# A fused four-layer token mixer: one pair of products earlier, the state's transfers one step later, and its last quarter on DVE

**Profiler page.** How to read it: one execution, slowest core, us unless ns; L and a number is a source line. 1 busy time by engine, 2 the same in 40 slices (tenths; PEclk the granted TensorE clock), 3 DMA queues, 4 the chain that set the end, 5 groups by cost and what they waited for, 6 DMA issues and landing times. The chain is left out here.

```text
span 4444.8 us, 41912 instructions
## 1 busy us (share of the span) xinstructions
PE 3111.0 (70%) x12866; PEld 2258.6 (51%) x12866; DVE 3348.8 (75%) x3164; ACT 1574.4 (35%) x2921; POOL 1915.9 (43%) x1134
## 2 busy tenths in 40 slices
PE   7767765664868869879869779769759167555564
PEld 5545554443646647657647557547637144223232
DVE  6999999249886886886886886886887924565564
ACT  5545543045444345444344444444434400000000
POOL 0000000028686676677677677677667830000000
PEclk9888887776989989989889889879879577555555
DMA  7455452443568568468469469458547337999999
GB/s 305 181 237 214 184 242 121 129 140 89 137 189 225 134 179 229 130 192 231 125 180 242 128 180 245 128 170 239 132 141 207 85 103 286 423 423 423 423 423 397
DMA packets 246093, 954.51 MB, mean 215 GB/s; under 512 B 15552, under 2 KB 85696, under 8 KB 237712
## 3 DMA queue, kind: packets, MB, share of 16 engines
q1 hardware_dynamic: 175264, 649.95, 40.0%
q0 software_dynamic: 36848, 151.38, 17.0%
q10 hardware_dynamic: 33792, 151.00, 8.2%
HBM read 635.83 MB, written 184.32 MB: 185 GB/s over the span
## 5 line engine op out<-in xcount | busy, mean ns | idle before, releaser
L1295 DVE TENSOR_TENSOR_SCAN st<-dA,work_ps 128x1152 f32<-128x1152 f32 x384 | 980.8, 2554 | 234.9 <-ACT dA L1095 110.2
L899 PE MATMUL mm_ps<-us,wring 128*128 128x288 f32 x3072 | 784.9, 413 | 331.8 <-DVE us L296 322.2
L818 POOL TENSOR_TENSOR st<-st,bc 128x1152 f32<-128x1152 f32 x288 | 784.2, 2723 | 360.5 <-DVE st L1295 360.5
L1095 ACT ACTIVATE dA<-xr,neg_a 128x256 f32<-128x256 f32 x1536 | 652.6, 500 | 665.6 <-DVE st L1295 617.5
L899 PEld LDWEIGHTS mm_ps<-us,wring 128*128 128x128 f32 x3072 | 592.6, 194 | 506.1 <-DVE us L296 226.7
L899 PE MATMUL mm_ps<-hid,wring 128*128 128x288 f32 x2304 | 631.0, 437 | 140.0 <-DVE us L1247 63.4
L401 PE MATMUL sums<-xb,st_con 128*128 128x288 f32 x2048 | 531.9, 425 | 207.8 <-DMA xb<-x_dram 207.8
L899 PEld LDWEIGHTS mm_ps<-hid,wring 128*128 128x128 f32 x2304 | 474.2, 207 | 294.5 <-issue 124.4
L401 PEld LDWEIGHTS sums<-xb,st_con 128*128 128x128 f32 x2048 | 407.9, 200 | 331.4 <-issue 214.1
L1486 DVE TENSOR_TENSOR xa<-xa,acc 128x1152 f32<-128x1152 f32 x256 | 336.6, 1351 | 273.0 <-DMA xa<-x_dram 258.8
L1440 PE MATMUL acc<-ap_spread,turned 9*128 9x288 f32 x2048 | 323.5, 737 | 299.7 <-DVE xa L1486 275.8
(11 more groups left out here) (164 smaller groups left out, 3971.7 us busy)
## 6 DMA issues: line engine op xcount, KB each, us to landing
xb<-x_dram SPq DMA_DIRECT2D x64, 2304.0 KB, 14.2
xa<-x_dram SPq DMA_DIRECT2D x64, 2304.0 KB, 49.3
out_dram<-xa ACTq DMA_DIRECT2D x64, 2304.0 KB, 31.1
wring<-outw_dram SPq DMA_DIRECT2D x128, 768.0 KB, 5.9
wring<-inp_dram SPq DMA_DIRECT2D x96, 768.0 KB, 5.0
xr<-st POOLq DMA_DIRECT2D x96, 576.0 KB, 5.7
wring<-pe_dram SPq DMA_DIRECT2D x64, 768.0 KB, 5.2
odd<-st POOLq DMA_DIRECT2D x80, 576.0 KB, 5.1
```

The lines of the kernel that those rows point to most:

```text
L818: pool.tensor_tensor(to, v, bc[:, STATE + q * NS:STATE + (q + 1) * NS, :], ALU.mult).then_inc(weighted, 1)
L899: ins = pe.matmul(mm_ps[:, k, 0:TOK], lhs(n), rhs(n), start=(n == 0), stop=(not plus and n == ksteps - 1))
L1095: ins = act.activation(v, d, func, bias=bias, scale=neg_a[:, h, a:a + 1])
L1295: dve.tensor_tensor_scan(st[:, n % NST, :], dA[:, n % NDA, :], drive_ps, 0.0, ALU.mult, ALU.add).then_inc(scanned, 1)
```

**Old kernel.**

| | before |
|---|---|
| measured, median of 3 | 4443.29 us |
| profiled execution | 4446.52 us, span 4444.8 us |
| mean granted TensorE clock | 0.806 |
| PE busy | 3111.0 us (70%) |
| DVE busy | 3348.8 us (75%) |
| ACT busy | 1574.4 us (35%) |
| POOL (GpSimd) busy | 1915.9 us (43%) |
| DMA mean | 215 GB/s |

**Computes.**

```python
xp = x.reshape(B, C, 3, H // 3, 3, W // 3).mean(axis=(3, 5))   # 9 tokens of 2048
tok = xp.reshape(B, C, 9).transpose(0, 2, 1) @ pe_w + pe_b      # 768
h = layernorm(tok) * ln_g + ln_b
xs, z = split(h @ in_w)                                         # 1536 each
xc = silu(depthwise_conv3(xs) + conv_b)
d_r, Bp, Cp = split(xc @ xproj_w)                               # 48, 16, 16
delta = softplus(d_r @ dtproj_w + dtproj_b)
s = exp(delta * A) * s + delta * Bp * xc                        # scan over the 9 tokens
y = (s * Cp).sum(-1) + xc * D_param
out = (y * silu(z)) @ out_w                                     # 2048, resized to 24 x 12
```

**Change tried.** The second pair of z products goes from step 5 to step 3. GpSimd's accumulating DMA for a quarter comes one step later, and with it the squares and sums, except for the last quarter: DVE adds that one by two instructions (R, then P), in step 20, and its squares and sums keep their steps. SP still stores a quarter at the old step, and its loads of P and R follow the moved sums.

```diff
-STATE_STEP = [BACK_STEP[c * JC + JC - 1] + COPY_LAG for c in range(CHUNKS)]
-CHUNK_STEP = [n + 2 for n in STATE_STEP]
+COPIED_STEP = [BACK_STEP[c * JC + JC - 1] + COPY_LAG for c in range(CHUNKS)]
+STATE_STEP = [n + 1 for n in COPIED_STEP]
+CHUNK_STEP = [n + 2 - (c == CHUNKS - 1) for c, n in enumerate(STATE_STEP)]
 SUM_STEP = [n + 1 for n in CHUNK_STEP]
...
-Z_STEP = [n for n in (0, 5, 13, GN_STEP + 1, LN_STEP, IN_STEP[-1] + 1) for _ in range(2)]
+Z_STEP = [n for n in (0, 3, 13, GN_STEP + 1, LN_STEP, IN_STEP[-1] + 1) for _ in range(2)]
...
+    def added_state(t, c):
+
+        if c == CHUNKS - 1:
+            return last_added, 2 * t.s
+        per = CHUNKS // 2 - c % 2
+        return pr_added[c % 2], ((t.s - 1) * per + c // 2 + 1) * 16
...
-                    if ("store", c) not in done and step >= STATE_STEP[c]:
+                    if ("store", c) not in done and step >= COPIED_STEP[c]:
...
-                    if ("s", c) not in done and step > STATE_STEP[c]:
+                    if ("s", c) not in done and step > COPIED_STEP[c]:
...
-                                after(pr_added[c % 2], uses)
+                                after(*added_state(t, c))
...
-                        for c in on(n, STATE_STEP):
+                        for c in on(n, STATE_STEP[:-1]):
                             add_state(t, 1 - t.h, c)
...
+                if t.back is not None and n == STATE_STEP[-1]:
+
+                    c = CHUNKS - 1
+                    for j in range(c * JC, (c + 1) * JC):
+                        k, uses = t.bank("out", j)
+                        dve.wait_ge(mm_free[k], FREE + uses + 1)
+                    dve.wait_ge(pr_full[c % 2], (s * (CHUNKS // 2) + c // 2 + 1) * 32)
+                    for v in (ldr[c % 2], xy[:, h, c * CHUNK:(c + 1) * CHUNK]):
+                        dve.tensor_tensor(v, v, lds[:, c % 2, :], ALU.add).then_inc(last_added, 1)
```

More of the change, by code:

```diff
@@ L572, in layers @@
     s_stored = [sem(f"s_stored{i}") for i in range(2)]
-    pr_added = [sem(f"pr_added{i}") for i in range(2)]
+    pr_added, last_added = [sem(f"pr_added{i}") for i in range(2)], sem("last_added")
     bc_stored = sem("bc_stored")
@@ L968, in norm_sums @@
                     if t.back is not None:
-                        pe.wait_ge(pr_added[c % 2], ((t.s - 1) * (CHUNKS // 2) + c // 2 + 1) * 16)
+                        pe.wait_ge(*added_state(t, c))
                     else:
@@ L1029, in front_step @@
                     if t.back is not None:
-                        act.wait_ge(pr_added[c % 2], ((t.s - 1) * (CHUNKS // 2) + c // 2 + 1) * 16)
+                        act.wait_ge(*added_state(t, c))
                     else:
```

**Estimate beforehand.** DVE's recurrence sets the pace, but PE bounds the stretch from yhat to GroupNorm. The z pair takes 5.98 us out, the transfers and last quarter count zero; 1 us net in each of six slots gives 4437 us, range 4408 to 4463.

**After the run.** Run time stayed within half a per cent, up by 0.5%.

The changed kernel takes 4467.32 us (median of 5 runs, 4461.4 to 4470.12), the kernel before 4443.85 us in the same comparison: ratio 1.005, 95% interval 1.0039 to 1.0061. It is 0.5% slower; 4437 us were forecast, with 4463 us as the upper end of the range.

The account below looks back on a forecast made before the run.

Parts of the forecast that it names:

- zero too: Last copy to GroupNorm: transfer and PE's 7.10 us wait go, DVE additions come in, again about 18 us; no net change.
- the strongest way to slower: Last quarter's load of P and R lands late; DVE's recurrence waits 3 to 4 us in six slots, 4463 us.
- slower: Outcome for the whole kernel: more time than before, beyond the 0.2% band, chance 0.28.
- I count zero: Quarters' transfers one step later: second starts some 6 us later, but a P and R load moves behind PE's weights; net zero.
- the gain was to stay where the idle time is longer: Output product 0: late weights eat the z pair's 5.98 us in one slot, not where PE idles longer before yhat.

**Why the prediction was wrong.**

The forecast was 4437 us, faster by a hair. The kernel took 4467.32 us, 0.5% slower, outside the range of 4408 to 4463 us.

**The main cause**, the largest term of the added time in each slot, is the pair of two parts of the change: the last quarter's addition stands in DVE's own order, in step 20 of the recurrence, and SP loads the P and R which it adds to (the modes that are carried between layers) one weight chunk later. DVE stands 7.7 to 8.3 us for that load in each of the six middle slots (48.5 us in all). The additions start 5.1 us behind the last output product instead of the 0.7 us that the early load allows, and GroupNorm, which follows 17.06 us behind them, comes 22.1 instead of 18.3 us behind that product. With the loads of P and R put back alone, GroupNorm came 18.3 us behind it again and the changed kernel took 4449.6 us: 18 of the 24 us are back (16 by the ratios). The DVE addition alone made the kernel before faster (ratio 0.9975), the late loads alone too (0.9966); both together gave 1.0013, where the two gains by themselves would make 0.9941. So neither is the cost; their meeting is, at some 32 us against the two gains.

**The last quarter, "zero too": this is the step that failed.** The prediction let DVE's additions begin at the last copy, about 18 us ahead of GroupNorm, and so counted nothing for them. It named the wait for the load of P and R only as the strongest way to slower (the load lands 4 us behind the last copy, 3 to 4 us in each of six slots, 4463 us), in a case "slower" with a chance of 0.28. That case was the one that happened, and its size was right: 3.8 us a slot behind the last product. The trace of the kernel before made it the likeliest case. There SP issued the next weight chunk at 2081.04, a load of P and R took 9.0 us in the median from issue to landing, and the last product ended at 2087.08; by these numbers (an estimate) the load lands 3 to 4 us behind that product, and DVE has been free since 2084.5. In the changed kernel the load goes out behind output product 14, 5.5 us before the last product ends, in every slot, and DVE's wait for it ended 10.2 to 10.8 us after it was issued. With its load in place, the DVE addition is as the prediction had it: alone it put GroupNorm 18.0 us behind the last product instead of 18.3 us, at two additions of 1.35 us. It was then worth 11 us by the ratios (0.9975). In the profiled execution 1.1 us a slot of that lies between yhat and GroupNorm and 1.9 us between GroupNorm and the next yhat. Why that stretch is shorter was not settled; the late loads alone show the same, 1.7 us.

**The quarters one step later: "I count zero".** This failed too. Moved alone, the three transfers cost 0.27% (4454.55 us, 12 us by the ratio). It is also what took the time out of the range, whose upper end was the load's wait alone: the DVE addition with the late loads took 4447.59 us, and with the three transfers a step later as well (the whole change but for the z pair) 4468.2 us, 21 us more by the ratios. So the three transfers are the second cause, 2.2 to 2.5 us a slot between yhat and the last output product. What the prediction looked at, PE's wait for weights behind the second transfer, did go: 9.6 us in six waits before, 2.1 us in two with the transfers later. The cost is at another buffer. SP may load the next quarter of the state only when the transfer out of the same buffer is done, and PE waits 2.1 us for it. The sums behind that wait run at the lower clock: 3.55 us instead of 2.19 us in the kernel before for eight of them. In the changed kernel a wait of 2.06 us is followed by a stretch with a granted clock of 0.50, the level of 1.2 GHz. The Trainium skill, TensorE: Matmul & The Clock Gate, Part 1, has the clock pass either four or all eight of eight pulses; the 0.50 and 1.00 of the windows agree.

**The z pair: the gain was to stay where the idle time is longer.** This failed. The second pair of z products, moved ahead of output product 0, did run in PE's idle time, and took 5.98 us out of the chain. But four z products then hold all four PSUM banks. Output product 0 needs the bank of z product 0, and DVE frees that in step 2, one drive, one scan and two updates behind yhat: output product 0 started 4.3 to 4.5 us late in the four slots with the long idle time. In the two others it waited for its weights, 5.9 to 6.4 us; that part was foreseen. Moved alone, the pair gave a ratio of 0.9994 (0.9985 to 1.0004), which can't be told from nothing. With the banks freed ahead of yhat, output product 0 started within 0.25 us in the four slots and the kernel took 4440.34 us, no less: the chain then stopped at output product 2 for the next bank and at output product 11 for its weights. The Trainium skill, Perfetto Trace Analysis, section Matmuls, asks that independent products rotate through different PSUM banks so that the evacuation of one overlaps the next. The trace shows the other side of it: a ring of four banks that is filled ahead of a wait is a wait of 4.4 us behind it.

**What the whole is made of.** By their ratios, the DVE addition with late loads costs 6 us, the three later transfers 12 us, and the z pair gives 3 us: 15 of the 22 us that the whole change's ratio of 1.005 stands for. Each of the four ratios is known to within some 4 to 5 us, so the 7 us that are left are not clear of noise, and nothing shows that they belong to any part; with the z pair put back the kernel took 4468.2 us, so nothing points to the z pair. Taken out of the whole, either cause gives back most of the loss: the late loads 16 us, the three transfers (with the z pair at its old step) some 21 us.

**What to carry to other kernels.**

When work moves from a helper with slack to the engine that paces the kernel, everything that it waits for must be in place by then: a load that landed some 4 us behind the last product cost nothing while GpSimd waited for it and 3.8 us a slot when DVE did. When a table of steps is shifted, follow each stream that takes its place from it, loads and buffer releases too, and compute where each lands. Before products are put ahead of a wait, count the banks that they hold until the consumer's next turn.

**What the runs showed that I had not expected.**

- Loading P and R later, alone, made the kernel 0.34% faster (4426.48 us, ratio 0.9966), in part since two loads of 576 KB no longer stood ahead of weights that PE needed (1.9 us a slot from yhat to the last product). A gain of 1.7 us a slot behind GroupNorm has no cause shown.
- An idle time of 2.06 us on PE, busy without a gap ahead of it, was followed by 6.7 us at a granted clock of 0.50. In the kernel before, one of 1.95 us was followed by an output product in 6.09 us at 1.00, so the length of the wait alone does not settle it. Two rows of the kernel after, one window with that wait at its end, one behind it:

```profile
2034.00:2040.00 6.00, 4.27 (x18) 3.02 (x16) 5.70 (x5) 4.00 (x9) 5.71 (x3) 1.00 0.99 258
2040.30:2047.00 6.70, 6.67 (x19) 5.25 (x20) 1.96 (x1) 0.90 (x3) 5.97 (x5) 0.50 1.01 280
```

- DVE's order passes a wait on to everything behind it. The Trainium skill, TensorE: Matmul & The Clock Gate, section Architectural detail, says of ACT and DVE that their queues are strictly first in, first out; the trace agrees, with three scans, an update and two additions held by one load, 17.06 us from the additions to GroupNorm in all six slots.
